# The spread product in 128 rows, and the first attention's keys multiplied out of the second attention's PSUM bank

### What does this kernel compute?

```python
# first attention: within a token, over its heads; q = k = v
kx = modulated_linear(x, s, k_aff_w, k_aff_b, k_w, k_b).reshape(B, N, 16, 8)
scores = einsum('bnhd,bnjd->bnhj', kx, kx) / sqrt(8)
out = einsum('bnhj,bnjd->bnhd', softmax(scores), kx).reshape(B, N, 128)
x0 = modulated_linear(out, s, o_aff_w, o_aff_b, o_w, o_b)
# gates w[n, e] over 16 experts, then
q = einsum('ne,neh->nh', w, einsum('nc,ech->neh', x0, q_proj))   # k and v alike
attn = softmax(q @ k.T / sqrt(128))                              # second attention, 128 tokens
out = sum over e of (w[n, e] * (attn @ v)) @ o_proj[e]
```

### What was edited?

`wT`, `sel_raw` and `sel` get 128 rows in place of 48. GpSimd zeroes `wT` at the start, ScalarE still writes rows 0 to 47 only, and the selector's other rows are zeros; the spread matmul contracts over 128 rows.

The keys are transposed into bank 6 in place of bank 7. `kk` and `kd` are copied from there, and `product` reads its first operand from bank 6, the second still from `kk`. It starts after the second copy `kd1` in place of `kk1`. The second attention, which uses bank 6 too, moves two slots later, with waits in both directions.

```diff
-QT, SCORES, SOFT, PT, W_OUT, VT, PV, V_SPLIT, PROJ_OUT = 16, 17, 18, 19, 20, 20, 21, 22, 23
+QT, SCORES, SOFT, PT, W_OUT, VT, PV, V_SPLIT, PROJ_OUT = 16, 19, 20, 21, 22, 22, 23, 24, 25
...
-AW, MLP, TABLES, PARTS = 40, 87, 98, 129
+AW, MLP, TABLES, PARTS = 40, 89, 98, 129
...
-    sel_raw = whole("sel_raw", [LO + E0, E0])
+    sel_raw = whole("sel_raw", [P, E0])
...
-    wT = [whole(f"wT{k}", [LO + E0, BLK], F32R) for k in range(2)]
+    wT = [whole(f"wT{k}", [P, BLK], F32R) for k in range(2)]
...
-    sel = at(R, 0, "sel", [LO + E0, E0, P], F32R)
+    sel = at(R, 0, "sel", [P, E0, P], F32R)
...
         def keys(b):
...
-                w.wait_ge(*keys_act.at(0, "kd1"))
+                w.wait_ge(*keys_act.at(0, "k3"))
...
         def keys_turned(b):
             w.wait_ge(*keys_act.at(b, "k3"))
-            for j in range(TILES):
-                i = turn(bank[7][:, col(j)], kT[:, col(j)])
+            if b > 3:
+                w.wait_ge(*attn_dve.at(b - 4, "lo"))
+            elif b > 0:
+                w.wait_ge(*prod_dve.at(b - 1, "p3"))
+                w.wait_ge(*keys_act.at(b - 1, "kd1"))
+            for j in range(TILES):
+                i = turn(bank[6][:, col(j)], kT[:, col(j)])
...
         def values_turned(b):
...
-                w.wait_ge(*keys_act.at(b + 1, "kd1"))
+                w.wait_ge(*keys_act.at(b + 1, "k3"))
...
         def scores(b):
...
+            if b + 3 < NBLK:
+                w.wait_ge(*prod_dve.at(b + 3, "p3"))
+                w.wait_ge(*keys_act.at(b + 3, "kd1"))
...
         def product(b, j):
...
-                w.wait_ge(*keys_act.at(b, "kk1"))
+                w.wait_ge(*keys_act.at(b, "kd1"))
...
-            e.tensor_tensor(prod, view(k0, 0, [[HD, HEADS], [0, 9], [1, HD]]),
+            e.tensor_tensor(prod, view(bank[6][:, col(j)], 0, [[HD, HEADS], [0, 9], [1, HD]]),
                             view(k0, 0, [[HD, HEADS], [HD, 9], [1, HD]]), ALU.mult).then_inc(
...
         def keys_copied(b):
...
-                e.activation(kk[:, :, i * P:i * P + width], banks4[7][:, :, 0:width], ACT.Copy).then_inc(
+                e.activation(kk[:, :, i * P:i * P + width], banks4[6][:, :, 0:width], ACT.Copy).then_inc(
...
-                             bank[7].rearrange("p (t h d) -> p t d h", t=TILES, d=HD), ACT.Copy).then_inc(
+                             bank[6].rearrange("p (t h d) -> p t d h", t=TILES, d=HD), ACT.Copy).then_inc(
...
         def weights_copied(b):
...
-            e.activation(wT[b % 2], bank[7][0:LO + E0, :], ACT.Copy).then_inc(*route_act.up(b, "wT"))
+            else:
+                w.wait_ge(*zeroed.at(0, f"wT{b}"))
+            e.activation(wT[b % 2][0:LO + E0, :], bank[7][0:LO + E0, :], ACT.Copy).then_inc(*route_act.up(b, "wT"))
...
+        for k in range(2):
+            e.memset(wT[k].bitcast(F32), 0.0).then_inc(*zeroed.up(0, f"wT{k}"))
```

More of the change, by code:

```diff
@@ L368, in build @@
     setup_act = signal("setup_act", "tanh", "awexp")
-    zeroed = signal("zeroed", "whl0", "whl1", "row")
+    zeroed = signal("zeroed", "whl0", "whl1", "wT0", "wT1", "row")
     weight_hi = signal("weight_hi", "w")
@@ L1001, in setup @@
             w.wait_ge(loaded["sel"], 16)
-            e.tensor_copy(sel, sel_raw.unsqueeze(2).broadcast_to([LO + E0, E0, P])).then_inc(*setup_dve.up(0, "sel"))
+            e.tensor_copy(sel, sel_raw.unsqueeze(2).broadcast_to([P, E0, P])).then_inc(*setup_dve.up(0, "sel"))
         def product(b, j):
@@ L2220, in layout @@
         .astype(np.float32)
-    sel = np.zeros((LO + E0, E0), np.float32)
+    sel = np.zeros((P, E0), np.float32)
     sel[np.arange(E0), np.arange(E0)] = sel[LO + np.arange(E0), np.arange(E0)] = 1
```

### What did one profiled run look like?

How to read it: one execution, slowest core, us unless ns; L and a number is a source line. 1 busy time by engine, 2 the same in 40 slices (tenths; PEclk the granted TensorE clock), 3 DMA queues, 4 the chain that set the end, 5 groups by cost and what they waited for, 6 DMA issues and landing times.

```text
span 941.7 us, 13774 instructions
## 1 busy us (share of the span) xinstructions
PE 793.0 (84%) x3525; PEld 559.8 (59%) x3525; DVE 722.4 (77%) x1980; ACT 552.9 (59%) x1557; POOL 529.1 (56%) x472
## 2 busy tenths in 40 slices
PE   2113697999999999999899899998889989899991
PEld 1001464666766766766677667665545666787781
DVE  5797978878988988889978866858787685555762
ACT  4423343558657767677556658659775655466660
POOL 1555568295484682863764543547552774575551
PEclk9999999999999999999999999998597989799995
DMA  3399919970000000000000000014012221135324
GB/s 118 104 250 144 143 40 147 139 88 1 1 12 1 0 1 1 1 5 1 1 14 27 24 14 14 27 33 173 18 49 63 70 60 50 57 89 159 105 66 148
DMA packets 71473, 57.84 MB, mean 61 GB/s; under 512 B 5501, under 2 KB 64965, under 8 KB 71269
## 3 DMA queue, kind: packets, MB, share of 16 engines
q1 hardware_dynamic: 65316, 43.38, 25.8%
q0 software_dynamic: 6080, 13.58, 4.3%
HBM read 27.50 MB, written 29.44 MB: 60 GB/s over the span
## 4 chain that ended last, share of the span: by engine, by line
PE 63%; DVE 18%; issue 6%; ACT 5%; POOL 4%; DMA 2%; SPq 1%; DVEq 0%; POOLq 0%; ACTq 0%
PE bank L628 9%; PE bank L629 7%; PE bank L635 7%; PE bank L551 6%; PE bank L617 5%; POOL av_l L1961 3%; PE bank L680 3%; PE bank L682 2%; PE bank L681 2%; PE bank L887 2%; PE bank L888 2%; PE bank L892 2%; PE bank L862 2%; DVE z_l L1183 2%; PE bank L865 2%
## 5 line engine op out<-in xcount | busy, mean ns | idle before, releaser
L1967 POOL TENSOR_TENSOR zl_l<-z_l,zh_l 128x512 fp32r<-128x512 f32 x128 | 170.1, 1331 | 187.7 <-ACT zh_l L1722 187.5
L1772 ACT ACTIVATE terms<-bank,w_out_l 128x128 f32<-128x128 f32 x512 | 163.5, 493 | 89.0 <-PE bank L682 88.0
L628 PE MATMUL bank<-zh_l,wqkvhi_l 128*128 128x512 f32 x384 | 168.2, 438 | 0.4 <-ACT qT_l L1731 0.4
L1961 POOL TENSOR_TENSOR av_l<-sc_l,kd_l 128x512 f32<-128x512 f32 x124 | 150.1, 1234 | 31.4 <-ACT sc_l L1667 23.9
L629 PE MATMUL bank<-zh_l,wqkvlo_l 128*128 128x512 f32 x384 | 154.1, 401 | 0.0
L1183 DVE TENSOR_TENSOR z_l<-x0T_l,bank 128x512 f32<-128x512 f32 x128 | 87.1, 681 | 44.0 <-PE bank L617 41.8
L635 PE MATMUL bank<-zl_l,wqkvhi_l 128*128 128x512 f32 x384 | 113.2, 404 | 0.0
L2021 POOL DMA_INDIRECT planes<-res_l,dest_l x78 | 76.1, 975 | 56.3 <-DVE dest_l L1502 29.4
L1722 ACT ACTIVATE zh_l<-z_l 128x512 fp32r<-128x512 f32 x128 | 84.4, 659 | 30.8 <-PE bank L635 15.4
L628 PEld LDWEIGHTS bank<-zh_l,wqkvhi_l 128*128 128x128 f32 x384 | 73.5, 191 | 42.5 <-issue 28.8
L1059 DVE TENSOR_REDUCE osum_l<-av_l 128x32 f32<-128x512 f32 x128 | 82.7, 677 | 11.9 <-POOL av_l L1961 11.5
(11 more groups left out here) (292 smaller groups left out, 1856.0 us busy)
## 6 DMA issues: line engine op xcount, KB each, us to landing
sorted<-zero_row SPq DMA_DIRECT2D x2, 8775.0 KB, 68.6
xs_l<-sorted SPq DMA_DIRECT2D x78, 65.0 KB, 1.8
parts_l<-planes SPq DMA_DIRECT2D x16, 256.0 KB, 5.2
w_raw<-in_w_ff SPq DMA_DIRECT2D x8, 384.0 KB, 6.3
qT_l<-in_w_qkv SPq DMA_DIRECT2D x12, 192.0 KB, 2.5
xT_l<-in_xT SPq DMA_DIRECT2D x8, 256.0 KB, 4.5
x<-in_x_tok SPq DMA_DIRECT2D x1, 2048.0 KB, 10.0
out<-x SPq DMA_DIRECT2D x8, 256.0 KB, 2.4
```

The costliest lines, as they stand in the source:

```text
L628: e.matmul(bank[i], wqkv[0][:, k, i, :], zh[n % RING], start=k == 0, stop=False)
L1772: e.activation(terms[four // 2][:, :, n % 8], ob[:, col(i)], ACT.Copy, bias=0.0, scale=w_out[b % 2][:, j, n:n + 1]).then_inc(*out_act.up(b ...
L1961: e.tensor_tensor(dst, p, v, ALU.mult).then_inc(*av_made.up(av_count(b, n)[0], "av"))
L1967: e.tensor_tensor(zl[n % RING], z[n % 3], zh[n % RING].bitcast(F32), ALU.subtract).then_inc(*z_split.up(n, "z"))
```

### What were the times without the change?

| | before |
|---|---|
| time, median of 3 runs (lowest to highest) | 937.88 us (935.11 to 938.74) |
| profiled execution: its own time / its span | 943.48 us / 941.7 us |
| mean granted TensorE clock | 0.942 |
| busy: TensorE / VectorE / ScalarE / GpSimd | 793.0 / 722.4 / 552.9 / 529.1 us |
| spread matmuls: first and last start | 89.9 and 614.3 us |
| spread starts in 293.3 to 419.5 us | 33, so 3.94 us apart |
| keys' product: shortest / median / longest | 1.35 / 1.69 / 6.61 us |
| TensorE idle before the spread at 161.78 us | 5.63 us, until VectorE's scaled input |
| chain that ended last | TensorE 63%, VectorE 18%, issue 6%, ScalarE 5%, GpSimd 4% |

### What was predicted before the run?

From 200 to 500 us TensorE was taken to bound the kernel. 937.9 - 20 (spread) - 9 (two long products) - 3 (other products) + 4 (costs) gave about 910 us, range 892 to 929 us.

### What happened to the run time?

New time over old: 0.9702, so faster.

The changed kernel takes 909.9 us (904.5 to 913.4, 10 runs) against 937.1 us before (935.1 to 941.8, 10 runs). The ratio is 0.9702, 95% interval 0.9675 to 0.9729: 27 us, or 3%, faster.

What follows compares the result with a forecast made beforehand.

Steps and rivals of the forecast that it cites:

- The row count: In each slot's spread matmul, 128 rows remove the late starts behind it: 0.31 us a slot, 128 slots, 40 us at most.
- I count half, 20 us: Of the spread's 40 us only 20 us counted, as half the slots hold 3.8 us of GpSimd work and hardly shorten.
- 9 us for two long products, the rest some 3 us: Keys' product from PSUM: two products of 6.6 us give about 9 us on the path, the rest some 3 us.
- 20 us of VectorE's time: All 32 keys' products fall from 1.97 us on average to nearly 1.35 us: 32 x 0.6 = 20 us of VectorE.
- The costs, 4 us: Second attention two slots later, its wait for the product, the product's wait for both key copies, memsets: about 4 us lost.
- The way to slower: Denser TensorE gets clock 0.90 instead of 0.98 over 400 us: 35 us lost, near 945 us; slower by over 0.5%: 0.06.

### Why was the prediction right in its number and wrong in its shares?

**Main cause.** The 27 us come from two things together that bring almost nothing apart. The spread product in 128 rows takes about 0.4 us of TensorE's time out of each slot. With the shorter slots GpSimd ran without a pause where it had paused before, and VectorE's keys' product, with both operands in SBUF, ended only 1.2 us after such a run of GpSimd instructions: it took up to 6.3 us, against 1.35 us with one operand in PSUM, and TensorE waited 3.1 us for what VectorE does next. With the 128-row spread alone the kernel took 935.8 us, with the keys' part alone (keys in bank 6, one operand read from there, the second attention two slots later) 934.6 us, with both 909.9 us (before: 937.1 us). Put only the product's operand back to SBUF in the changed kernel and it takes 932.8 us. When GpSimd was given half of its attention products, the keys' part was worth about 1 us (896.0 against 895.0 us, two runs each, uncertain by several us) in place of 26 us (935.8 against 909.9 us), which shows that most of its worth is the collision with GpSimd. That the PSUM operand removes it shows in the changed kernel, where GpSimd worked without a pause from 299.81 to 330.11 us and the product within that run took 1.35 us:

```profile
325.18 2.42 POOL L1971 TENSOR_TENSOR av_l<-sc_l,kd_l 128x512 f32<-128x512 f32 x2
327.56 2.55 POOL L1977 TENSOR_TENSOR zl_l<-z_l,zh_l 128x512 fp32r<-128x512 f32 x2
...
325.85 1.35 DVE L1020 TENSOR_TENSOR prod_l<-bank,kk_l 128x1152 f32<-128x1152 f32 x1
```

**The row count: right, somewhat undersized.** The forecast took 0.31 us a slot from the starts behind the spread. With the 0.08 us ahead of it, it is 0.4 us; slots in which TensorE never waits went from 3.4 to 3.0 us. With row counts changed from expert to expert in one kernel, 48 and 64 rows cost it and 96 and 128 do not. The Trainium skill (TensorEngine Tiling (Array Packing), Key Properties) says that a change of tiling mode drains TensorE, and among its modes are 128 rows and 64 rows. The traces fit that, with 0.43 us to the next start at 48 and 64 rows and 0.23 to 0.24 us at 96 and 128, if a plain matmul of at most 64 rows counts as such a change; the drain itself no trace shows.

**"I count half, 20 us", because GpSimd bounds half of the slots: this reason failed.** Its sum, 3.8 us of GpSimd work a slot, was right, its effect was not: GpSimd falls behind over some slots (it worked without a pause from 299.81 to 330.11 us) and catches up in the others (it then waited over 2 us for each of its next three inputs), and with half of its products left out a steady block of the changed kernel (16 slots in the middle of the main stage) took the same time (58.45 us both). GpSimd's own pace did cost time, but at the start: of the 15 us that leaving out half of its products gained, 12 us lay before the middle of block 1. What it did to the 128-row gain was through VectorE: on its own the spread brought 2 to 3 us, not 20 us, since in the steady blocks the one product that met a busy GpSimd grew from 2.4 to 6.3 us and held the next scaled input back. TensorE idled 3.13 us for it, and its granted clock then fell to 0.50 for some 3 us, which cost another 1.2 us. Beside the keys' part the same 128 rows were worth 25 us (934.6 against 909.9 us), near the forecast's 20 us, but not for its reason.

**"9 us for two long products, the rest some 3 us": wrongly sized.** The forecast read two products of 6.6 us; the kernel before has one of 6.61 us and one of 4.80 us. It priced the product by the waits in the kernel before, 20 us of VectorE's time, most of it off the path. Alone the keys' part did bring only 3 us. But beside the faster slots the operand in PSUM was worth 23 us, because the waits that it removes lay on the path there: with the operand in SBUF and all else changed, three products that had taken 2.4 us in the kernel before took 5.5 to 6.7 us, beside the two of 4.8 and 6.6 us. The trace of that kernel, the shortest of its executions, accounts for 14 of the 23 us. The forecast added two gains, each read in a profile in which the other was absent. Added spread first, its share came out at 2 us and the keys' at 26 us, where the forecast had 20 us and, with the costs taken off, 8 us. The total fell on 910 us since one share was too high by about what the other was too low. That was luck.

**The Trainium skill on that wait** (SBUF — State Buffer, Who interferes with whom): a VectorE instruction with two SBUF inputs contends with a GpSimd instruction that reads SBUF, and one with at most one SBUF input, outside the 2-port modes, does not. The traces agree: products with both operands in SBUF took up to 6.7 us, and all 32 with one in PSUM took 1.34 to 1.36 us, also where GpSimd worked without a pause.

**The costs, 4 us (second attention two slots later, its waits, the memsets): separated in part.** From the last spread to the end it is 327.4 us before and 328.3 us after, so the second attention's two slots cost at most 1 us at the end. In the steady block, the tenth slot takes 5.6 us in the changed kernel; it took 3.5 us before and 4.8 us with the 128-row spread alone. VectorE does 5.7 us of other work between two scaled inputs there (351.81 to 357.47 us), and TensorE idles 2.01 us:

```profile
351.12 0.69 DVE L1191 TENSOR_TENSOR z_l<-x0T_l,bank 128x512 f32<-128x512 f32 x1
...
352.60 1.33 DVE L1228 TENSOR_REDUCE x<-terms 128x128 f32<-128x1152 f32 x1
...
354.29 1.20 DVE L1033 TENSOR_REDUCE mx_l<-sc_l 128x64 f32<-128x1024 f32 x1
355.52 1.59 DVE L1035 TENSOR_TENSOR sc_l<-sc_l,mx_l 128x1024 f32<-128x1024 f32 x1
...
357.47 0.67 DVE L1191 TENSOR_TENSOR z_l<-x0T_l,bank 128x512 f32<-128x512 f32 x1
...
358.19 0.50 PE L622 MATMUL bank<-wT,sel_l 128*128 128x512 f32 x1 [2.01 <-DVE z_l L1191]
```

The keys' part lengthens the second half of a steady block: to 29.4 us from 28.2 us beside the 128-row spread, and to 31.2 us from 29.5 us alone. The operand is not the reason, for with it put back to SBUF and the rest of the keys' part kept that half takes 29.4 us too. Which of the rest it is, the second attention's place, the bank or a wait, was not tried.

**The way to slower** was a lower clock under denser work. The mean granted clock stayed at 0.942, and was 1.00 in the stretch from 300 to 400 us in both. In a steady block it did fall with the 128-row spread alone and with the operand put back to SBUF, to 0.50 and 0.54, and there TensorE had idled before (3.13 and 2.25 us) and not worked more densely.

### What carries over to other kernels?

Price a faster engine by what its speed does to its neighbours: here up to 0.4 us gained in a slot closed another engine's pauses, and a third engine lived on those pauses. When two engines share something, ask for each long instruction of one whether a pause of the other let it through, and whether the change keeps that pause. And before adding two gains, ask whether each would still be that size with the other in place; if not, run each alone.

### What did the runs show of the hardware?

- A VectorE product with both operands in SBUF does not get in between GpSimd instructions that follow each other directly. Issued while GpSimd worked, it ended 1.22 us after GpSimd's uninterrupted run did: with 2.41 us recorded in the kernel before, 6.33 us with the 128-row spread alone and 5.45 us with the operand put back to SBUF, against 1.35 us in the best case. The wait is booked as the instruction's own duration, so VectorE looks busy in it.
- The cost of a short contraction among 128-row matmuls has a step between 64 and 96 rows: 0.42 to 0.43 us to the next start at 48 and 64 rows, 0.23 to 0.24 us at 96 and 128 rows.
- A wait of TensorE can cost more than its length. After 3.13 us idle the granted clock was 0.50 from 353 to 355 us with the 128-row spread alone, and matmuls started 0.43 us apart in place of 0.23 us; after 2.25 us idle with the operand put back to SBUF it was 0.54 from 342 to 344 us. After 2.01 us idle in the changed kernel it stayed at 1.00.
